# One-hot columns and lookups of the last chunk spread over steps 4 to 7, float32 squares in the first five blocks, second-layer and top-layer work regrouped

### What is the reference?

```python
def reference(dense_ctx, ids, tables, W_top1, b_top1, W_top2, b_top2, W_top3, W0, W1):
    e = stack([tbl_f[ids[:, f]] for f in range(39)], axis=1)      # 512 x 39 x 16
    x0, h, outs = e, e, []
    for W in (W0, W1):                                            # 128 x (39*39), 128 x (39*128)
        Wr = W[:, :, 0].reshape(128, 39, h.shape[1])
        h = einsum('bfd,bqd,hfq->bhd', x0, h, Wr)
        outs.append(h)
    z = sum(concatenate(outs, axis=1), axis=2)                    # 512 x 256
    h = concatenate([z, dense_ctx], axis=1)                       # 512 x 272
    h = maximum(h @ W_top1 + b_top1, 0)                           # 512
    h = maximum(h @ W_top2 + b_top2, 0)                           # 256
    return h @ W_top3
```

### Which lines change?

- The one-hot columns for chunks 2 and 3, made in steps 1 to 3 before (14 of them, 5+5+4), are made in steps 1 to 6 (2, 3, 2, 2, 3, 2). The lookups of chunk 3, all in steps 3 and 4 before, are in steps 6 and 7, in columns of top_ps beside those of the second layer's sum, which they share the bank with.
- In blocks 0 to 4 the squares go in as one plain float32 matmul with a tile of float32 weights of its own; the second squaring on ScalarE and the split on VectorE fall away there. In the other blocks the split stands behind the low parts of the second half, ahead of the next block's products, and the squares matmul stands right behind the low-part matmuls, ahead of the lookups and of the second half of the sums.
- The waits for the weights w1 and for the tower's weights, which stood ahead of step 1 on TensorE (on ScalarE for the tower's), stand where these are first used.
- z2 goes in one piece of 13 fields at the end of a step, top2 at the end too, and top3 in the step after it. ScalarE keeps h1 earlier in the step, and y one step later. The fill of TensorE is in steps 1 to 3 alone and writes sums_ps.

```diff
--- before.py
+++ after.py
@@ -58,19 +58,19 @@
 M1, M2 = TOP1 // P, TOP2 // P
 TOP1_HALVES = (range(0, M1 // 2), range(M1 // 2, M1))
 
-Z2_CUTS = (0, 6, 8, FIELDS // 3)
 EARLY = 1
 DMAS_IN = 16
 ID_ROWS = BATCH // 64
 HOT_COLS = HOT * PARTS * D
 
 
-MADE = {0: [(1, 3), (1, 4), (1, 5), (1, 6)], 1: [(2, 0), (2, 1), (2, 2), (2, 3), (2, 4)],
-        2: [(2, 5), (2, 6), (3, 0), (3, 1), (3, 2)], 3: [(3, 3), (3, 4), (3, 5), (3, 6)]}
+MADE = {0: [(1, 3), (1, 4), (1, 5), (1, 6)], 1: [(2, 0), (2, 1)], 2: [(2, 2), (2, 3), (2, 4)], 3: [(2, 5), (2, 6)],
+        4: [(3, 0), (3, 1)], 5: [(3, 2), (3, 3), (3, 4)], 6: [(3, 5), (3, 6)]}
+LOOKED_UP = {0: MADE[0], 2: MADE[1], 3: MADE[2], 4: MADE[3],
+             6: MADE[4] + MADE[5], 7: MADE[6]}
+TAKEN_OUT = {0: 1, 4: 2, 7: 3}
 
 DENSE_STEP = CHUNK_BLOCKS + 2
-LOOKED_UP = {0: MADE[0], 2: MADE[1], 3: MADE[2][:2], 4: MADE[2][2:] + MADE[3]}
-TAKEN_OUT = {0: 1, 3: 2, 4: 3}
 IN_HEAD = [(1, 0), (1, 1), (1, 2)]
 RING = 10
 
@@ -141,12 +141,13 @@
         products = [sb(f"products{i}", [P, PER_HALF, COLS], F32) for i in range(2)]
         products_hi = [sb(f"products_hi{i}", [P, PER_HALF, COLS], F32R) for i in range(2)]
         products_lo = [sb(f"products_lo{i}", [P, PER_HALF, COLS], F32R) for i in range(2)]
+        w0_squares = sb("w0_squares", [P, H], F32)
         squares = sb("squares", [P, COLS], F32)
         squares_hl = sb("squares_hl", [P, COLS], F32R)
         h1_sb = sb("h1_sb", [P, BLOCK, D], F32)
         h1t = sb("h1t", [P, GROUPS, H], F32)
 
-        masks_sb = sb("masks_sb", [P, PER_TILE + 2], F32)
+        masks_sb = sb("masks_sb", [P, PER_TILE + 3], F32)
         diag = [sb(f"diag{i}", [P, PER_TILE, GROUPS * SLOTS], F32) for i in range(2)]
         sums = sb("sums", [P, 2, SLOTS, CHUNK], F32)
 
@@ -254,7 +255,10 @@
             return (turn_ps, top_ps)[m][:, 0:CHUNK]
 
 
-        hot_ps = top_ps[:, 0:HOT_COLS].rearrange("p (s u d) -> p s u d", s=PARTS, u=HOT)
+        def hot_ps(c):
+            first = CHUNK if c == CHUNKS - 1 else 0
+            return top_ps[:, first:first + HOT_COLS].rearrange("p (s u d) -> p s u d", s=PARTS, u=HOT)
+
         last_z2 = h1_ps[:, 0:CHUNK]
         last_y = sums_ps[0:1, 1, 0:CHUNK]
 
@@ -447,7 +451,9 @@
 
             def split_squares(n):
 
-                dve.wait_ge(squares_ready, 2 * (n + 1))
+                if n < EXACT_BLOCKS:
+                    return
+                dve.wait_ge(squares_ready, 2 * (n + 1) - EXACT_BLOCKS)
                 nc.vector.scalar_tensor_tensor(squares_hl[:], squares_hl[:].bitcast(F32), masks_sb[:, PER_TILE:PER_TILE + 1],
                                                squares[:], ALU.mult, ALU.add) \
                     .then_inc(squares_split, 1)
@@ -497,10 +503,9 @@
                     take_third(n + 1, k + 1)
                     stack_parts(n + 1, k + 1, False)
                 take_lo(n, 1, False)
+                split_squares(n)
                 if more:
                     multiply(n + 1, k + 1, 0, False)
-                split_squares(n)
-                if more:
                     take_lo(n + 1, 0, False)
                 if more > 1:
                     take_rest(n + 2, k + 2, False)
@@ -527,6 +532,9 @@
                 .then_inc(w0_step, 1)
             dve.wait_ge(w0_step, 3)
             dve.wait_ge(select_loaded, 3 * DMAS_IN)
+
+            nc.vector.tensor_scalar(w0_squares[:], w0_ab_sb[:, TILES, :], masks_sb[:, PER_TILE + 2:PER_TILE + 3], None,
+                                    ALU.mult).then_inc(w0_step, 1)
             nc.vector.scalar_tensor_tensor(w0_hi[:, TILES, :], w0_hi[:, TILES, :].bitcast(F32),
                                            masks_sb[:, PER_TILE + 1:PER_TILE + 2], w0_ab_sb[:, TILES, :], ALU.mult, ALU.add) \
                 .then_inc(w0_step, 1)
@@ -585,16 +593,19 @@
 
             def square(n, k, first):
 
-                if not first:
-                    act.wait_ge(squares_split, n)
+                if 0 < n <= EXACT_BLOCKS:
+                    act.wait_ge(h1_done, n)
+                elif n:
+                    act.wait_ge(squares_split, n - EXACT_BLOCKS)
 
                 nc.scalar.activation(squares[:], kept[k % 2][:, 0, :], ACT.Square) \
                     .then_inc(squares_ready, 1)
 
             def square_hi(n, k, first):
 
-                if not first:
-                    act.wait_ge(h1_done, n)
+                if n < EXACT_BLOCKS:
+                    return
+                act.wait_ge(h1_done, n)
                 nc.scalar.activation(squares_hl[:], kept[k % 2][:, 0, :], ACT.Square) \
                     .then_inc(squares_ready, 1)
 
@@ -680,23 +691,25 @@
                 else:
                     keep_outer(n, k, 1, False)
                 square(n, k, False)
-                take_h1t(n - 1)
                 if first:
                     take_second(n + 1, k + 1)
+                take_h1t(n - 1)
+                if c and k % CHUNK_BLOCKS == 1:
+                    keep_y(c - 1)
                 take_hi(n, 1, False)
+                square_hi(n, k, False)
                 if mlp:
                     keep_top1(c, 0)
                 if more:
                     keep_outer(n + 1, k + 1, 0, False)
                     keep_middle(n + 1, k + 1, False)
-                keep_sums(n - 1, k - 1, sums_c, [0])
-                square_hi(n, k, False)
-                keep_sums(n - 1, k - 1, sums_c, [1])
+                keep_sums(n - 1, k - 1, sums_c, [0, 1])
                 if mlp:
                     keep_top1(c, 1)
                 if more:
                     take_hi(n + 1, 0, False, [0])
-                if n in TAKEN_OUT:
+                keep_h1(n, False)
+                if n in TAKEN_OUT and c is None:
                     keep_hot(TAKEN_OUT[n])
                 keep_sums(n - 1, k - 1, sums_c, [2])
                 if more:
@@ -707,19 +720,18 @@
                     keep_top2(c)
                 if c is not None and k % CHUNK_BLOCKS == 3:
                     keep_z2(c)
+                    if n in TAKEN_OUT:
+                        keep_hot(TAKEN_OUT[n])
                 keep_sums(n - 1, k - 1, sums_c, [3])
                 if more > 1:
                     take_second(n + 2, k + 2)
                 if more and n + 1 < SPREAD_BY_ACT:
                     spread_rows(n + 1, k + 1)
-                keep_h1(n, False)
-                if mlp:
-                    keep_y(c)
 
             def keep_hot(c):
 
                 act.wait_ge(one_hot_used, HOT * (c + 1))
-                copy(hot_sb[c][:], hot_ps).then_inc(hot_ready, 1)
+                copy(hot_sb[c][:], hot_ps(c)).then_inc(hot_ready, 1)
 
             act.dma_start(hot_ids_sb[:], hot_ids).then_inc(hot_ids_loaded, DMAS_IN)
             act.dma_start(hot_bounds_sb[:], hot_bounds).then_inc(hot_ids_loaded, DMAS_IN)
@@ -737,7 +749,7 @@
             act.wait_ge(one_hot_used, HOT)
             act.wait_ge(zeroed, 1 + 2 * CHUNK_BLOCKS)
             for s in range(PARTS):
-                copy(parts[0][32 * s:32 * s + 32, FREE:FREE + HOT, :], hot_ps[0:32, s]).then_inc(first_placed, 1)
+                copy(parts[0][32 * s:32 * s + 32, FREE:FREE + HOT, :], hot_ps(0)[0:32, s]).then_inc(first_placed, 1)
             keep_hot(0)
             act.wait_ge(w0_step, 1)
             copy(w0_hi[:], w0_ab_sb[:]).then_inc(w0_step, 1)
@@ -751,8 +763,9 @@
             spread_rows(0, 0)
             for n in range(EARLY):
                 early_step(n)
-            act.wait_ge(top_loaded, 5 * DMAS_IN)
             for n in range(EARLY, BLOCKS):
+                if n == DENSE_STEP:
+                    act.wait_ge(top_loaded, 5 * DMAS_IN)
                 c = (n - 1) // CHUNK_BLOCKS
                 step(n, n, (n + 1) // 2, c, c - 1 if c else None, BLOCKS - 1 - n)
                 if n == DENSE_STEP:
@@ -786,14 +799,16 @@
         def _(pe):
             def look_up(c, u):
 
+
                 if u == 0 and c:
                     pe.wait_ge(hot_ready, c)
                 t = c * HOT + u
                 pe.wait_ge(one_hot_ready, t + 1)
                 for k in range(hot_tiles[u]):
-                    last = nc.tensor.matmul(hot_ps[:, :, u, :], one_hot[t % RING][:, k, :],
+                    last = nc.tensor.matmul(hot_ps(c)[:, :, u, :], one_hot[t % RING][:, k, :],
                                             hot_parts[:, hot_first_tile[u] + k],
-                                            start=(k == 0), stop=(k == hot_tiles[u] - 1))
+                                            start=(k == 0 and c < CHUNKS - 1),
+                                            stop=(k == hot_tiles[u] - 1 and c < CHUNKS - 1))
                 last.then_inc(one_hot_used, 1)
 
             def place_middle(n, k, first):
@@ -855,9 +870,14 @@
 
             def layer_squares(n):
 
-                pe.wait_ge(squares_split, n + 1)
-                nc.tensor.matmul(h1_ps[:], w0_hi[:, TILES, :], squares_hl[:],
-                                 start=False, stop=True).then_inc(h1_done, 1)
```

(59 more changed lines are left out.)

### What does the profiler show before the change?

The page is one execution under the profiler, slowest core; times in us unless marked ns, Lnnn a source line. Parts: engine busy times, 40 slices in busy tenths (PEclk is TensorE's granted clock), DMA queues, the critical chain, the costliest instruction groups (busy, mean ns, idle before and its releaser), DMA issues.

```text
span 236.1 us, 4153 instructions
## 1 busy us (share of the span) xinstructions
PE 206.6 (88%) x1488; PEld 152.7 (65%) x1488; DVE 173.3 (73%) x250; ACT 155.4 (66%) x327; POOL 139.9 (59%) x132
## 2 busy tenths in 40 slices
PE   0753894898988899999899899999998999999996
PEld 0231551555554577878677678787877787878995
DVE  4497996378989889898998778989878789731000
ACT  2514746486868778797887877878787868736103
POOL 3777778777777777777787777777776000000000
PEclk9975897699999999999999999999999999999999
DMA  4751695100000100010000010100000000000000
GB/s 121 155 202 14 177 386 154 11 11 13 4 10 7 12 8 9 6 16 6 9 8 10 6 12 6 12 7 10 7 8 7 0 0 3 0 0 4 0 3 0
DMA packets 9305, 8.47 MB, mean 36 GB/s; under 512 B 5507, under 2 KB 8195, under 8 KB 9156
## 3 DMA queue, kind: packets, MB, share of 16 engines
q1 hardware_dynamic: 4760, 6.64, 9.1%
q0 software_dynamic: 4096, 1.06, 4.9%
q10 hardware_dynamic: 428, 0.50, 0.8%
HBM read 7.85 MB, written 0.01 MB: 33 GB/s over the span
## 4 chain that ended last, share of the span: by engine, by line
PE 57%; DVE 5%; ACT 4%; issue 3%; DVEq 0%; ACTq 0%
PE top_ps L902 9%; PE sums_ps L877 7%; PE h_ps L845 7%; PE h_ps L852 6%; PE h_ps L846 6%; PE h_ps L1049 4%; PE outer_ps L829 3%; PE top_ps L928 2%; PE turn_ps L868 2%; PE top_ps L915 1%; PE top_ps L920 1%; ACT products_hi L550 1%; PE turn_ps L807 1%; DVE stack L415 1%; PE h_ps L840 1%
## 5 line engine op out<-in xcount | busy, mean ns | idle before, releaser
L324 POOL DMA_INDIRECT emb<-table,rows_sb x128 | 139.7, 1091 | 42.0 <-issue 38.7
L444 DVE TENSOR_TENSOR products_lo<-products,products_hi 128x1024 fp32r<-128x1024 f32 (+1 forms) x54 | 53.2, 1006 | 19.5 <-ACT products_hi L550 16.6
L550 ACT ACTIVATE products_hi<-products 128x1024 fp32r<-128x1024 f32 (+1 forms) x54 | 46.5, 880 | 14.7 <-issue 9.3
L845 PE MATMUL h_ps<-products_hi,w_hi 128*128 128x512 f32 x86 | 41.9, 487 | 0.0
L432 DVE TENSOR_TENSOR products<-outer_ps,kept 128x1024 f32<-128x1024 f32 x32 | 38.8, 1211 | 2.6 <-ACT kept L550 1.9
L550 ACT ACTIVATE sums<-sums_ps 128x320 f32<-128x320 f32 x61 | 26.6, 437 | 12.3 <-PE sums_ps L877 11.3
L846 PE MATMUL h_ps<-products_hi,w_lo 128*128 128x512 f32 x86 | 34.3, 399 | 0.0
L902 PE MATMUL top_ps<-sums,w_sb 128*128 128x128 f32 x234 | 31.4, 279 | 0.5 <-issue 0.5
L902 PEld LDWEIGHTS top_ps<-sums,w_sb 128*128 128x128 f32 x234 | 29.4, 192 | 2.4 <-issue 1.2
L852 PE MATMUL h_ps<-products_lo,w_hi 128*128 128x512 f32 x86 | 26.0, 405 | 0.0
L877 PE MATMUL sums_ps<-diag,h1t 64*128 64x160 f32 x248 | 25.2, 322 | 0.0
(11 more groups left out here) (109 smaller groups left out, 285.9 us busy)
## 6 DMA issues: line engine op xcount, KB each, us to landing
w_sb<-w SPq DMA_DIRECT2D x1, 2496.0 KB, 12.0
emb<-table,rows_sb POOLq DMA_INDIRECT x128
wtop_sb<-wtop SPq DMA_DIRECT2D x2, 512.0 KB
parts<-hot_sb SPq DMA_DIRECT2D x45, 7.0 KB, 1.8
hot_all<-rows_dram SPq DMA_DIRECT2D x1, 672.0 KB
sums<-hot_table ACTq DMA_DIRECT2D x1, 464.0 KB, 3.9
sums<-w_ab SPq DMA_DIRECT2D x1, 448.0 KB, 5.3
sums<-w_ba SPq DMA_DIRECT2D x1, 448.0 KB, 6.3
```

Source lines behind the costliest of these rows:

```text
L324: nc.gpsimd.indirect_dma_start(emb[k][:, j, :], None, table, bass.IndirectOffsetOnAxis(ap=rows_sb[:, n, j:j + 1], axis=0),).then_inc(gathe ...
L444: nc.vector.tensor_tensor(products_lo[h][:, tiles, :], products[h][:, tiles, :], products_hi[h][:, tiles, :].bitcast(F32), ALU.subtract).t ...
L550: return nc.scalar.activation(out_, in_, ACT.Copy)
L845: nc.tensor.matmul(h1_ps[:], w0_hi[:, w, :], hi, start=(w == 0 and not exact), stop=False)
```

### What were the times without the change?

| | |
|---|---|
| median of 3 runs | 237.09 us (236.38 to 237.78) |
| the profiled execution: its time | 237.91 us |
| the profiled execution: its span | 236.1 us, granted clock 0.964 in the mean |
| PE, matmul busy | 206.6 us (88%) |
| DVE busy | 173.3 us (73%) |
| ACT busy | 155.4 us (66%) |
| POOL busy (gathers) | 139.9 us (59%) |
| chain that ended last, by engine | PE 57%; DVE 5%; ACT 4%; issue 3% |

### What was predicted before the run?

VectorE was taken to bound steps 2 to 4, TensorE next. 3 + 4 - 3 - 1.5 = 2.5 us gained, and a little for a better early clock, gave 234.3 us, between 231.3 and 237.0; faster 0.75.

### Faster or slower?

Run time went up by 2.8%.

The changed kernel takes 244.06 us (median of 4 runs, 243.50 to 244.99) against 237.44 us before (4 runs, 236.38 to 238.68). The ratio is 1.028, with a 95% interval of 1.022 to 1.034: slower by 6.6 us. The profiled execution took 244.25 us, with a span of 242.4 us.

What follows compares the result with a forecast made beforehand.

Steps and rivals of the forecast that it cites:

- the wait in step 1: Step 1, TensorE idle 3.48 us for w1: block 2's outer matmuls can start near 43, not 46.09; 3 us gained.
- steps 2 to 4: Seven one-hot tiles (4.5 us) and splits leave VectorE; 1 us gained in each of steps 2 and 3, 2 in step 4.
- steps 5 to 7: Seven tiles return to VectorE, 58 lookup matmuls (about 1.5 us) to TensorE; 0.5, 1.2 and 1.2 us lost, 3 us.
- the next limit: Steps 2 to 4: TensorE, busy 10.45 us plus some 0.5 for float32 squares, bounds next once VectorE is relieved.
- The steps of the tower: top3 no longer waits, but ScalarE waits for z2 and top2 at the step's end; 1.5 us lost net.
- The prediction's way to the other side: ScalarE's late waits cost each stack 1 us from step 5, early gain stops at 3: about 239 us; slower 0.11.

### Why was the prediction wrong?

The prediction was 2.5 us of gain; the kernel lost 6.6 us, at 244.06 us against 237.44. Three of the four terms of its sum missed: the wait in step 1 gave 0.6 us and not 3, steps 2 to 4 gave nothing and not 4, and steps 5 to 7 lost 5.8 us and not 3. (Turn n is TensorE's transpose of h1 of block n; step n runs from turn n-1 to turn n. Where stretches are compared, they are of one execution of each kernel.)

**The wait in step 1, forecast at 3 us gained.** TensorE had stood idle for 3.48 us until the weights w1 landed, and the outer matmuls of block 2 started late. With only those waits moved, in the kernel before, the time fell from 237.58 to 236.95 us: 0.6 us. The early start is real, 42.89 in place of 46.09 us, but TensorE then waits for another load. ScalarE, the outer matmuls and the layer's matmuls of the kernel after, from its timelines:

```profile
40.38 0.31 ACT L558 ACTIVATE parts<-emb 128x128 bf16<-128x128 f32 x1 [2.69 <-DMA emb<-table,rows_sb]
...
42.89 0.63 PE L844 MATMUL outer_ps<-stack,select_sb 128*128 128x512 bf16 x1 [4.29 <-DVE stack L419]
...
45.25 2.07 PE L855 MATMUL h_ps<-products,sums 128*128 128x512 f32 x2
```

And the windows of that stretch, idle and then busy:

```profile
38.60:42.90 4.30, 0.01 (x1) 0.14 (x3) 1.42 (x4) 2.46 (x5) 3.36 (x4) 0.92 0.16 24
42.90:49.50 6.60, 6.60 (x19) 3.94 (x19) 4.27 (x4) 2.84 (x5) 5.14 (x4) 0.54 0.10 13
```

After 4.3 us of idling the granted clock is 0.54 in the mean for the next 6.6 us, near the lower of its two levels (1.2 of 2.4 GHz). Before, the slow stretch lay ahead of the outer matmuls (39.5 to 46.1 us, 0.55): TensorE was busy there for 5.50 us and idle for 1.07 us at its end, and the matmuls behind it ran at the full clock (46.1 to 50.0 us, 1.00). The Trainium skill, in "TensorE: Matmul & The Clock Gate", "What's actually happening", calls the half clock the default that activity lifts; this trace agrees. Here the clock is at 1.00 again from 49.5 us on. What the forecast missed is that a start made earlier by shortening one wait was followed by slower matmuls. With the waits alone moved, the head start had shrunk to 0.56 us by the second half of the sums (49.46 us, 50.02 before). In the changed kernel, which has the float32 squares ahead of them, they start at 50.32 us.

**Steps 2 to 4, forecast at 4 us gained.** VectorE's load did fall, from 10.69 to 8.36 us in step 2, and the forecast named TensorE as the next limit. But steps 2 and 3 gained only 0.37 and 0.29 us (11.73 to 11.36, 11.87 to 11.58) where it said 1 us each, and step 4 gained 0.49 us where it said 2, by leaving work for later. The turns that close steps 2 and 4, before and after:

```profile
65.84 0.66 PE L868 MATMUL turn_ps<-ident_sb,h_sb 128*128 128x128 f32 x4 [1.28 <-ACT h_sb L550]
...
88.46 1.50 PE L902 MATMUL top_ps<-sums,w_sb 128*128 128x128 f32 x12
89.80 0.60 PE L868 MATMUL turn_ps<-ident_sb,h_sb 128*128 128x128 f32 x4
```

```profile
65.11 0.63 PE L888 MATMUL turn_ps<-ident_sb,h_sb 128*128 128x128 f32 x4 [0.84 <-ACT diag L637]
...
88.29 0.63 PE L888 MATMUL turn_ps<-ident_sb,h_sb 128*128 128x128 f32 x4 [2.59 <-DVE diag L468]
```

In steps 2 and 3 the wait ahead of the turn became shorter (0.84 us each, from 1.28 and 1.56), since ScalarE keeps h1 earlier. But TensorE's work did not fall with VectorE's: it was 10.21 and 10.42 us, 10.45 and 10.07 before. The squares went in as two listed matmuls of 0.59 us in place of one of 0.48. With the order and the schedule of before, putting the float32 squares back to float32r shortened steps 2 to 4 by 0.7 us (36.27 to 35.59).

Step 4 is another case. Behind the second half of the sums a chain of short instructions runs through ScalarE (third sum, high part, first part), VectorE (low part, rest, diag) and back to TensorE, 2.8 us from the end of the sums to turn 4 (85.49 to 88.29). Before, the squares matmul, five throw-away matmuls and 12 matmuls of the second layer ran beside it, and TensorE did not wait at all. The change moved the squares ahead of the sums, the second layer behind the turn, and left the throw-away matmuls out in this step. The wait of 2.59 us is what they had covered, and the 1.34 us of the second layer are paid in step 5 on top. With these counted in steps 5 to 7 for both kernels, steps 2 to 4 gained nothing (34.35 to 34.54 us).

**Steps 5 to 7, forecast at 3 us lost.** They lost 5.8 us. A run of the changed kernel with the columns and lookups alone put back won 5.0 us of them back (40.23 to 35.26). Right was that the seven one-hot tiles and the lookups come back on engines with no slack. Too small was the size: the forecast had counted seven tiles as 4.5 us where they leave, and only 3 us for tiles and lookups where they arrive. VectorE in step 6 of the kernel after:

```profile
101.06 1.86 DVE L363 TENSOR_TENSOR one_hot<-hot_all,hot_rows_of_tile 128x1024 bf16<-128x1024 int16 x3
...
105.17 1.83 DVE L448 TENSOR_TENSOR products_lo<-products,products_hi 128x1024 fp32r<-128x1024 f32 x2 [0.53 <-ACT products_hi L558]
...
109.92 2.02 DVE L448 TENSOR_TENSOR products_lo<-products,products_hi 128x1024 fp32r<-128x1024 f32 x2 [0.53 <-ACT products_hi L558]
```

Three tiles cost 1.86 us, 0.62 each, and each is paid nearly in full: VectorE's busy time of 11.28 us and the two waits of 0.53 us fill the step's 12.47 us almost wholly, and the step is 1.70 us longer than before. Before, the step had two such waits as well (0.53 and 0.66 us), and VectorE (9.54 us busy) and TensorE (10.77 of 10.77 us) both left no room. In step 7 the timelines show ScalarE's wait for the second layer, now in one piece at the end, and VectorE's wait behind it:

```profile
126.57 0.28 ACT L558 ACTIVATE z_sb<-top_ps 128x128 f32<-128x128 f32 x1 [1.42 <-PE top_ps L924]
...
127.74 0.29 DVE L405 TENSOR_TENSOR parts<-rest,parts 128x128 bf16<-128x128 f32 x1 [1.13 <-ACT parts L558]
```

The Trainium skill, in "PSUM — Partial Sum Buffer", "Engine vs sequencer instructions", calls the queues of ScalarE and VectorE strictly first in, first out. These rows agree: ScalarE's copy that VectorE needs stands behind one that waits for TensorE, though its own input was there from 125.87 us on.

**The steps of the tower, forecast at 1.5 us lost.** Steps 8 to 15 lost 0.7 us (91.06 to 91.77). The direction was right.

**The main cause.** The slowdown has two parts, by the stretch from turn 1 to turn 15 (159.85 us before, 166.54 after). The first is the schedule: with the one-hot columns and lookups alone put back the stretch is 163.94 us and the kernel takes 241.93 us (ratio to the kernel before 1.019, from 1.028). So it costs 2.6 us net: 5.0 us lost in steps 5 to 7 against 2.4 us won in steps 2 to 4.

The second and larger part, 4 us, comes of two other edits, and either of them is enough for it. With only the regrouping of the second layer and the tower left, the stretch is 163.99 us (ratio 1.012). With only the new order of the squares and their float32 form left, it is 163.78 us (ratio 1.015). With neither it is 159.90 us (ratio 0.996). That is why undoing either one alone, in the changed kernel, gave back just 0.8 or 1.7 us. The forecast had 1.5 us for the second layer and the tower, 0.5 us a step for the float32 squares, which it set off against VectorE's gain, and nothing for the order.

Why each costs that much is read from the traces; no run moved one of the pieces alone. They do not cost it in the same way:

- With only the regrouping left, TensorE waits 2.03 us ahead of turn 4 with nothing beside the chain described above, and 0.56 us ahead of turns 8 and 12. Another 1.5 us is the half clock of step 5, which the run with float32 squares besides did not have (11.03 us for that step against 12.54).
- With only the order and the float32 squares left, TensorE does not wait ahead of turn 4, and ahead of turns 2 and 3 it waits less than before. In steps 2 to 4 it has 1.95 us more work (34.56 against 32.61 us), and they cost 1.4 us; 1.0 us in steps 5 to 7 and 1.4 us in steps 8 to 15 are small waits, most of them of 0.2 to 0.5 us.

With both left the costs add up in steps 2 to 4 (1.2 and 1.4 us alone, 2.5 together), and hide each other from step 5 on (2.2 and 1.0 alone, 0.8 together; then 0.6 and 1.4 alone, 0.7 together). What makes them hide each other there, besides the half clock, stays open.

The half clock that the changed kernel itself shows in step 5 costs it nothing: with the throw-away matmuls also in step 4 it is gone, and the stretch stays at 166.48 us. The prediction's way to the other side, ScalarE's late waits at 1 us in each step from 5 on, was right in its direction. But the trace shows such a wait in step 7 (1.13 us), and steps 10 and 14 took 10.83 and 10.81 us against 10.77.

### What carries over to other kernels?

Where engines hand short pieces to each other at the end of each step, count what work of the busiest engine stands beside that chain before moving any of it: here turn 4 went from no wait to 2.59 us, with 1.34 us of the moved work still to be done behind it. When several edits are made at once, undoing them one by one in the changed kernel can show each as cheap (0.8 and 1.7 us here) where either one left in place alone costs 4 us; run each one alone in the kernel before as well, and look stretch by stretch at where the costs add up and where they do not. And compare traces from one fixed event to another: the stretch from turn 1 to turn 15 repeated within 0.06 us between two kernels that differ in a filler, while medians moved by 0.9 us. It is still one execution of each, and the clock can differ from one to the next: the run with the schedule put back had one execution at a mean granted clock of 0.993 and three at 0.951 to 0.964.

### What did the runs show of the hardware?

A wait of TensorE was paid a second time through the clock, or not, and its length alone did not decide it. After 2.03 us idle ahead of turn 4 step 5 ran at a mean granted clock of 0.86 and took 12.54 us, and after 1.43 us it ran at 1.00 and took 11.03 us. But after 2.59 us it ran at 0.86 in the changed kernel and at 1.00, in 10.94 us, with the one-hot schedule put back. Where VectorE set the pace, 0.86 and 1.00 gave the same time over steps 5 to 7 (40.23 and 40.17 us).
